# Graph network: full edge tiles with a list of tile-bin pieces in place of padded bins, and a longer gather ring

**Trace summary.** The page is one execution under the profiler, slowest core; times in us unless marked ns, Lnnn a source line. Parts: engine busy times, 40 slices in busy tenths (PEclk is TensorE's granted clock), DMA queues, the critical chain, the costliest instruction groups (busy, mean ns, idle before and its releaser), DMA issues. The chain is left out here.

```text
span 7661.1 us, 84930 instructions
## 1 busy us (share of the span) xinstructions
PE 4370.1 (57%) x18634; PEld 3348.9 (44%) x18635; DVE 3346.0 (44%) x10556; ACT 987.8 (13%) x2474; POOL 5051.4 (66%) x5585
## 2 busy tenths in 40 slices
PE   5765455555555559655555555553555555555555
PEld 3433344444333335433333333342555555555555
DVE  8894444455322223322222222223555555555555
ACT  4532000000000016100000000000111111111112
POOL 0004777777777750577777777773777777777772
PEclk8766555555555559655555555555555555555556
DMA  6324111111111149311111111116111111111112
GB/s 212 162 117 139 23 26 26 26 25 26 25 26 26 26 76 375 137 26 26 26 26 26 26 26 26 26 26 31 29 28 29 29 28 29 28 28 28 29 28 18
DMA packets 242317, 402.16 MB, mean 52 GB/s; under 512 B 134665, under 2 KB 136279, under 8 KB 216925
## 3 DMA queue, kind: packets, MB, share of 16 engines
q0 software_dynamic: 158720, 170.37, 13.3%
q1 hardware_dynamic: 82344, 225.26, 8.4%
q10 hardware_dynamic: 948, 3.44, 0.1%
HBM read 186.22 MB, written 212.51 MB: 52 GB/s over the span
## 5 line engine op out<-in xcount | busy, mean ns | idle before, releaser
L554 POOL DMA_INDIRECT ring<-message_table,idxr x3328 | 3229.6, 970 | 950.5 <-issue 786.6
L563 PE MATMUL ps<-ring,ohr 128*128 128x64 f32 x6656 | 2237.9, 444 | 1953.3 <-DMA ring<-message_table,idxr 1930.3
L563 PEld LDWEIGHTS ps<-ring,ohr 128*128 128x128 f32 x6656 | 1659.0, 312 | 2535.1 <-issue 2531.9
L576 DVE TENSOR_SCALAR ohr<-cst,arena 128x128 f32<-128x128 f32 x3328 | 891.2, 352 | 2946.7 <-PE ps L563 2946.4
L1507 POOL DMA_INDIRECT ring<-node_rows,wbuf x1632 | 1665.5, 1021 | 465.7 <-issue 396.2
L1453 PE MATMUL ps<-ring,ohr 128*128 x4032 | 925.2, 421 | 93.9 <-DVE ohr L1192 93.9
L1453 PEld LDWEIGHTS ps<-ring,ohr 128*128 128x128 f32 x4032 | 878.9, 330 | 163.0 <-issue 163.0
L1444 PE MATMUL ps<-identb,wbuf 128*16 128x128 bf16 x2016 | 257.2, 309 | 881.1 <-DVE wbuf L1184 881.1
L552 POOL TENSOR_TENSOR tick<-tick 1x1 f32<-1x1 f32 x416 | 76.1, 183 | 957.7 <-DMA message_table<-arena 950.6
L1220 DVE TENSOR_TENSOR arena<-arena,ps 128x65 f32 x2016 | 449.2, 223 | 521.5 <-issue 245.9
L538 ACT COPY idxr<-arena 128x8 int32<-128x8 int32 (+1 forms) x416 | 81.9, 197 | 4041.7 <-PE ps L563 4041.7
(11 more groups left out here) (221 smaller groups left out, 1776.9 us busy)
## 6 DMA issues: line engine op xcount, KB each, us to landing
message_table<-arena SPq DMA_DIRECT2D x74, 1056.0 KB, 4.0
message_table<-arena SPq DMA_DIRECT2D x74, 1024.0 KB, 3.9
ring<-message_table,idxr POOLq DMA_INDIRECT x3328, 2.4
ring<-node_rows,wbuf POOLq DMA_INDIRECT x1632, 2.5
message_table<-x2w SPq DMA_DIRECT2D x24, 1056.0 KB, 5.1
message_table<-ohr SPq DMA_DIRECT2D x24, 1024.0 KB, 5.3
wbuf<-in_L_gnn_W SPq DMA_DIRECT2D x4, 1040.0 KB, 10.2
node_rows<-x2w SPq DMA_DIRECT2D x1, 1788.5 KB, 24.0
```

The costliest lines, as they stand in the source:

```text
L554: nc.gpsimd.indirect_dma_start(payr[:, k, 0:D], None, table, bass.IndirectOffsetOnAxis(ap=idxr[:, k:k + 1], axis=0),).then_inc(slot[k], 16)
L563: ins = pe.matmul(ps[:, bass.ds(at[k - h * HALF] * D, D)], ohr[:, k, :], payr[:, k, 0:D], start=False, stop=False, skip_group_check=True)
L576: ins = nc.vector.tensor_scalar(ohr[:, k, :], iota, lo_f[:, bass.ds(i * U + k, 1)], norm[:, bass.ds(i * U + k, 1)], ALU.is_equal, ALU.mult)
```

**Old kernel.**

- time, median of three: 7664.33 us (7658.7 to 7666.49)
- profiled execution's own time: 7663.32 us
- its span: 7661.1 us
- busy: TensorE matmul / weight load: 4370.1 us (57%) / 3348.9 us (44%)
- busy: VectorE, ScalarE, GpSimd: 3346.0 us (44%), 987.8 us (13%), 5051.4 us (66%)
- granted TensorE clock, mean: 0.544
- first gather starts: 652.61 us

**Task.**

```python
def _rgcn_layer(x, src, dst, edge_type, W, Wl):      # 65 types, W: 65 x 64 x 64
    xw = jnp.einsum('nd,rdh->rnh', x, W)
    msg = xw[edge_type, src]
    key = dst * r + edge_type
    cnt = segment_sum(ones, key)
    norm = 1.0 / jnp.maximum(cnt[key], 1.0)
    agg = segment_sum(msg * norm[:, None], dst)
    return relu(agg + x @ Wl)

h = _rgcn_layer(_rgcn_layer(x, src, dst, type, W1, Wl1), src, dst, type, W2, Wl2)
x = layernorm(x + h)
x = layernorm(x + gat(x, edges, W, a, merge))   # 8 heads; softmax sums over the edges of a source
```

**Patch.** Bins are no longer counted or padded. The sorted edges are cut into full tiles (1612 with edges, 1616 gathered in each layer), and a list of 1664 pieces, one for each pair of a tile and a bin that share edges, tells TensorE which slot and which bin to take. The list is worked out after the sort: VectorE counts first nodes below each bin's end, TensorE sums the masks and picks nodes and weights of each piece's tile with one-hot matrices. The ring of both layers has 64 slots (16 before), GpSimd reads its indices from where the sort left them, SyncE counts the tiles that have landed, and GpSimd's batches are unrolled. The first table has 12 halves before the sort's first turn (32 before) and one and two halves in turn after a turn (one before).

```diff
-HALF = U // 2
+NT1 = 1616
+NK1 = 208
+NI1 = GB * NK1          # 1664 pieces, GB = 8 in a group
+PIECES = NI1 // 4
...
-        BEFORE = 32
+        BEFORE = 12
+        def halves_by(m):
+            return BEFORE + m + m // 2
...
-        def gather_rows(pool, l):
-            @passes(pool, NJ)
-            def _(i):
-                for h in range(2):
-                    wait(pool, ready[h], i + (GATHERED[l] + 1))
-                    wait(pool, pool_ticks, i * 2 + (h + 2 * GATHERED[l]))
-                    nc.gpsimd.tensor_tensor(tick[:, 0:1], tick[:, 1:2], tick[:, 2:3], ALU.add).then_inc(pool_ticks, 1)
-                    for k in range(h * HALF, (h + 1) * HALF):
-                        nc.gpsimd.indirect_dma_start(
-                            payr[:, k, 0:D], None, table, bass.IndirectOffsetOnAxis(ap=idxr[:, k:k + 1], axis=0),
-                        ).then_inc(slot[k], 16)
+        def gather_messages(pool, l):
+            for n in range(NT1 // GB):
+                wait(pool, tiles_in[l], (n + 1) * GB - U)
+                if n == RB // GB:
+                    pool.wait_ge(piece_plan_ready, 1)
+                if n >= RB // GB:
+                    need = nc.values_load_multi_w_load_instructions(
+                        at_need1[0:1, n - RB // GB:n - RB // GB + 1], engines=[pool.engine], min_val=1, max_val=NK1)[1]
+                    pool.wait_ge(groups_summed[l], need[0])
+                wait(pool, pool_ticks, l * (NT1 // GB) + n)
+                nc.gpsimd.tensor_tensor(tick[:, 0:1], tick[:, 1:2], tick[:, 2:3], ALU.add).then_inc(pool_ticks, 1)
+                for t in range(n * GB, n * GB + GB):
+                    nc.gpsimd.indirect_dma_start(
+                        ring[:, t % RB * D:t % RB * D + D], None, table, bass.IndirectOffsetOnAxis(ap=idx1[:, t:t + 1], axis=0),
+                    ).then_inc(slot[t % U], 16)
+
+        def confirm_tiles(sp, l, n):
+            @passes(sp, n // U)
+            def _(i):
+                for k in range(U):
+                    sp.wait_ge(slot[k], i * 16 + 16 * (GATHERED[l] + 1)).then_inc(tiles_in[l], 1)
+
+        def weigh_group(dve, l, j, h):
+            wait(dve, groups_summed[l], j - 1)
+            for k in range(GB):
+                ins = nc.vector.tensor_scalar(ohr[:, h * GB + k, :], iota, rel[:, bass.ds(j * GB + k, 1)],
+                                              weight[:, bass.ds(j * GB + k, 1)], ALU.is_equal, ALU.mult)
+            ins.then_inc(weighed[l], 1)
+
-        def sum_half(pe, l, i, h):
-            wait(pe, weighed[h], i + (l * NJ + 1))
-            at = tile_values(pe, binrow, i, h, NB - 1)
-            for k in range(h * HALF, (h + 1) * HALF):
-                wait(pe, slot[k], i * 16 + 16 * (GATHERED[l] + 1))
-                ins = pe.matmul(ps[:, bass.ds(at[k - h * HALF] * D, D)], ohr[:, k, :], payr[:, k, 0:D],
+        def sum_group(pe, l, j, h):
+            bins = batch_values(pe, at_bin1, j, (NB - 1) * D)
+            slots = batch_values(pe, at_slot1, j, (RB - 1) * D)
+            landed = nc.values_load_multi_w_load_instructions(
+                at_landed1[0:1, bass.ds(j, 1)], engines=[pe.engine], min_val=1, max_val=NT1)[1]
+            wait(pe, weighed[l], j + 1)
+            pe.wait_ge(tiles_in[l], landed[0])
+            for k in range(GB):
+                ins = pe.matmul(ps[:, bass.ds(bins[k], D)], ohr[:, h * GB + k, :], ring[:, bass.ds(slots[k], D)],
                                 start=False, stop=False, skip_group_check=True)
-            ins.then_inc(used[h], 1)
+            ins.then_inc(groups_summed[l], 1)
...
-            @passes(dve, NB + 1)
-            def _(b):
-                count_bin(b, before)
...
-            place_tiles()
...
+            node = work_a
+            ...
+            link(V.tensor_copy(node_parts[0], node))
+            link(V.tensor_tensor(node_parts[1], node, node_parts[0], ALU.subtract))
...
+            link(V.tensor_scalar(rows_y[0:NB, :], near1[0:NB, :], next_bin[0:NB, :], 0.0, ALU.is_lt, ALU.add, accum_out=firsts1))
+            ...
+            V.tensor_scalar(piece_mask[0:NB, :], tile_no[0:NB, :], steps1, None, ALU.is_ge).then_inc(piece_masks_ready, 1)
...
+            for c in range(4):
+                dve.wait_ge(pieces_counted, c + 2)
+                ...
+                for h in holding1(c):
+                    wait(dve, piece_choice_used, made - 3)
+                    V.tensor_scalar(piece_choice[made % 4], tiles, lane, float(P * h), ALU.subtract, ALU.is_equal).then_inc(piece_choice_made, 1)
+                    made += 1
+                if c:
+                    take_nodes(c - 1)
+            take_nodes(3)
+            dve.wait_ge(pieces_taken, 4).then_inc(piece_plan_ready, 1)
...
             for m in range(WEIGHTS):
                 turn_blocks(pe, m)
-                multiply(pe, 0, BEFORE + m, BEFORE + m + 1)
+                multiply(pe, 0, halves_by(m), halves_by(m + 1))
...
+            for c in range(4):
+                ...
+                for h in holding1(c):
+                    pe.wait_ge(piece_choice_made, made + 1)
+                    for k in range(2):
+                        pe.matmul(chosen_nodes(c), node_parts[k][:, h * P:h * P + P], piece_choice[made % 4], ...)
+                    for k in range(3):
+                        ins = pe.matmul(chosen_weights(c), weight_parts[k][:, h * P:h * P + P], piece_choice[made % 4], ...)
...
         def _(pool):
             pool.wait_ge(pads_written, 1)
             wait_table(pool, 0)
-            gather_rows(pool, 0)
+            pool.wait_ge(fields_ready, 1)
+            gather_messages(pool, 0)
             wait_table(pool, 1)
-            gather_rows(pool, 1)
+            pool.wait_ge(plan_ready, 1)
+            gather_messages(pool, 1)
```

More of the change, by code:

```diff
@@ L33 @@
 TOP = 1 << 18
-assert CB * P >= E + NB * P and FULL + 1 + NB <= CB
 TC = 352
@@ L55 @@
 assert NI >= -(-E // P) + NW - 1 and NT >= NI - NW + 1
+assert NT1 % U == 0 and NT1 >= -(-E // P) and NI1 == NT1 + NB - 1 and NI1 == CB
 def passes(eng, n):
@@ L82, in there @@
     return not isinstance(i, int) or 0 <= i * per + u < n
[L85 to L94, removed]
 def wait(eng, s, n):
@@ L100, in wait @@
         eng.wait_ge(s, n)
-C_ID, C_TRI, C_ONE, C_IOTA, C_IOB, C_W = 0, 128, 256, 384, 512, 512 + 50
-C_SIGN = C_W + 1
+C_ID, C_IOTA = 0, 128
+C_SIGN = 256
 C_LANE = C_SIGN + 1
-C_FILL = C_LANE + 1
-C_EDGE = C_FILL + NB + 1
+C_NEXT = C_LANE + 1
+C_EDGE = C_NEXT + 1
 C_T = C_EDGE + 12
@@ L235, in gnn_program @@
         step_masks = [t[:, 0:NI // 2].bitcast(BF16) for t in (rows_y, cols_x, cols_y, element)]
-        need_masks = [bin_of[:, 208 * g:208 * g + NT // GB] for g in range(4)]
+        need_masks = [need_area[:, 208 * g:208 * g + NT // GB] for g in range(4)]
         dst_word = work_b.bitcast(I32)
@@ L243, in gnn_program @@
         choice = [rows_x.bitcast(BF16)[:, wd * k:wd * k + wd] for k in range(4)]
+        carve(3 * CB // 2 + 256 - (off[0] - tail))
+        made1 = arena[:, tail:off[0]].bitcast(BF16)
+        halves = lambda t: [t.bitcast(BF16)[:, CB * k:CB * k + CB] for k in range(2)]
+        node_parts = [made1[:, CB * k:CB * k + CB] for k in range(2)]
+        weight_parts = [made1[:, 2 * CB:3 * CB], halves(work_b)[1], halves(work_a)[0]]
+        piece_mask, need_mask1 = halves(work_b)[0], made1[:, 3 * CB:3 * CB + NT1 // GB]
+        near1, rel, weight = work_a, lo_f, norm
+        piece_choice = [halves(work_a)[1][:, PIECES * k:PIECES * k + PIECES] for k in range(4)]
+        piece_bin = [type_words[:, 2 * PIECES + PIECES * k:3 * PIECES + PIECES * k] for k in range(2)]
+        piece_tile = [type_words.bitcast(I32)[:, PIECES * k:PIECES * k + PIECES] for k in range(2)]
         zacc = arena.rearrange("p (b z) -> p b z", z=ZW)
@@ L271, in gnn_program @@
         v = sem("v_chain")
[L272 to L278, removed]
+        piece_masks_ready = sem("piece_masks_ready")
+        pieces_counted = sem("pieces_counted")
+        piece_choice_made = sem("piece_choice_made")
+        piece_choice_used = sem("piece_choice_used")
+        weights_split = sem("weights_split")
+        pieces_taken = sem("pieces_taken")
+        piece_weights_taken = sem("piece_weights_taken")
+        piece_plan_ready = sem("piece_plan_ready")
         pads2_written = sem("pads2_written")
@@ L316, in gnn_program @@
         residual_loaded = sem("residual_loaded")
-        tiles_in = sem("tiles_in")
+        tiles_in = [sem(f"tiles_in{k}") for k in range(3)]
         windows_made = sem("windows_made")
@@ L342, in gnn_program @@
         slot = [sem(f"slot_dma{k}") for k in range(U)]
[L343 to L347, removed]
+        weighed = [sem(f"groups_weighed{l}") for l in range(2)]
+        groups_summed = [sem(f"groups_summed{l}") for l in range(2)]
+        GATHERED = [l * (NT1 // U) for l in range(3)]
         rows_in = sem("rows_in")
@@ L472, in sources @@
             if m >= FINAL:
```

(119 more changed lines are left out.)

204 lines of the change are left out of this document (77 added, 127 removed).

**Outcome.** Change in run time: -2.5%.

The kernel now takes 7469.81 us (median of four runs, 7461.21 to 7480.61) against 7661.93 us for the kernel before beside them: a ratio of 0.975, 95% interval 0.9733 to 0.9766. The prediction said 7443 us, 27 us less.

What follows compares the result with a forecast made beforehand. GpSimd's gathers were taken to set the pace in both message layers, at 1.26 us a tile. From 7664 us, 121 for fewer tiles and 100 for an earlier first gather were subtracted, giving 7443 us, range 7395 to 7505.

Steps and rivals of the forecast that it cites:

- The first gather: Ahead of the first layer: without VectorE's 50 bin counts the sort starts about 120 us earlier, the first gather 100 us earlier.
- the smaller head start of the table: First table on TensorE: 12 halves ahead instead of 32; 23 more during the sort take 80 us, so the sort sometimes waits.
- I therefore keep 1.26 us a tile and count tiles: Both message layers' gathers on GpSimd: 1664 tiles become 1616 in each, 96 fewer in all, saving 121 us.
- The 64 slots: Message layers' ring: GpSimd's idle time is nearly all issue, not waits for TensorE, so 64 slots instead of 16 give nothing.
- The piece plan: Behind the first table: some 50 us on VectorE and TensorE, hidden while 64 tiles (81 us) are gathered without it.
- The register reads on TensorE: Both layers: 17 reads per eight pieces instead of 8; at 11.7 us a group TensorE sets the pace, about 8100 us.

**Why the prediction came close, and where it was wrong.**

The kernel became faster by 2.5% for two reasons: the first gather starts 120.7 us earlier, and the gathers of the two message layers, 96 fewer, took 61 us less. The forecast was 100 and 121 us. That the total is only 27 us off is in part luck: a gain of 60 us that did not come was offset by 21 us more ahead of the first gather and by smaller differences that were not forecast.

**The first gather, forecast 100 us earlier: right in kind, 21 us too small.** VectorE no longer counts bins ahead of the sort. With the 50 counts put back alone the sort started at 128.5 us instead of 21.0, the first gather at 627.6 instead of 531.9, and the kernel took 7556 instead of 7470 us. The forecast that the smaller head start of the table would hold up the sort was right: the first turn waited 12.3 us, and the sort, which started 121 us earlier, ended only 106 us earlier. What the forecast put at nothing is the way from the sort's end to the first gather: 17 halves of the table are left there instead of 20, and it shrank from 107 to 93 us, which gave back what the waits had cost. The table's new order was needed for both: with 32 halves ahead of the first turn and one half after each turn, put back alone, the first turn waited 82.6 us, the way behind the sort was 107 us again, the first gather started at 610.4 us, and the kernel took 7532 us.

**"I therefore keep 1.26 us a tile and count tiles", 121 us: this step failed, by half.** The gathers of the two layers became 61 us shorter, not 121. In the second layer 48 tiles fewer saved 51.6 us (1.257 us a tile became 1.263). In the first they saved 9 us, because a tile went from 1.304 to 1.337 us. One price for both layers hid that VectorE sorts the edges for the attention layer during the first one, in bursts of a few microseconds behind each group's one-hot matrices, and that a gather under the sort's two-input instructions ends only 0.8 to 0.9 us behind a boundary between two of them. The change moved these bursts within the gathers (median start from 0.33 to 0.85 us after a gather's start), and the delay rose from 59 to 109 us over 110 bursts. Which part of the change moved them was not tested; with the bin counts or the old table order put back, the first layer's gathers still took 2158 and 2159 us.

Whether the place of the bursts makes the loss was tested by moving them. A fill, a write of zeros on VectorE that nobody reads, ahead of each group's matrices leaves the burst right behind the matrices: the first layer's gathers took 2138 us with a fill of 0.55 us and 2148 us with one of 1.02 us, instead of 2160. The first gave back 22 us and not all, as 14 bursts then began within 0.15 us of a gather's start and cost 1.29 us each. In the kernel before, too, the bursts follow the matrices directly, and for the longest bursts the delay was the start within the gather plus 1.33 us in both kernels. An estimate for all 110 bursts of the changed kernel, from the delays at the same starts in the other kernels without a fill behind the matrices, gives 0.94 us a burst, against 0.99 measured and 0.53 before; so the start explains nearly all of the loss. A fill of 0.62 us between the matrices and the burst removed it altogether (gathers 2102 us, the kernel 7432 us), and so did fills of 0.33 and 0.91 us (2106 and 2102 us), wherever the bursts then began: held gathers could end one instruction earlier. This is a remedy of another kind, and why it works is open.

**The 64 slots, said to give nothing by themselves: misjudged for the new scheme.** For the padded tiles it rests on the page before, where GpSimd's idle time ahead of its gathers is put down to issue (786.6 of 950.5 us) and none of it to TensorE; no run gave that kernel 64 slots. With pieces, a group that ends one batch of tiles also reaches into the next, and with the rings of the changed kernel cut to 16 slots, alone, GpSimd waited 449 us for TensorE and the kernel took 7881 us, more than before the change. The ring is what lets the pieces pay.

**The piece plan, said to be hidden behind the first 64 tiles: right.** VectorE took the plan's last nodes at 547.6 us, while GpSimd was busy with its first 64 tiles until 623 us; GpSimd's waits in the first layer name neither the plan nor TensorE.

**The register reads on TensorE (17 instead of 8 a group), given as the way to be slower at 8100 us: did not come.** TensorE waits for landed tiles nearly all of its idle time (2564.6 of 2571.8 us), and the second layer's gathers keep 1.26 us a tile. The price was also too low: 416 groups at 11.7 us are 4867 us, 808 more than 3232 tiles at 1.256 us, so that the sum would have been 8250 us.

The rest of the difference between 7443 and 7470 us is small: the stretch of the second table and that ahead of the attention layer's gathers, 4.6 and 6.3 us shorter, and the attention layer's gathers, 12 us longer, whose time differs by up to 24 us from one kernel's profile to the next.

**What to carry to other kernels.**

Before fewer tiles are multiplied by a mean time per tile, split the mean by what else runs beside them: over the two stretches of gathers the mean before was 1.28 us, 1.30 beside a sort and 1.26 without it, and only the second could be counted on. Work on an engine that is off the critical path still has a price if it holds up the engine that is on it, and that price can hang on a few tenths of a microsecond of phase, which any change of the waits moves. A deeper ring that promises nothing for the old scheme can be what the new one stands on, so a change of several parts is priced part by part in its own setting.

**What the runs showed of the hardware.**

Gathers that GpSimd prepares were held by VectorE's two-input instructions: under bursts of four such instructions of 128x832 (1.02 us each) a gather of 0.94 us took up to 2.85 us and ended, as the held gathers of the other bursts of that size, 0.8 to 0.9 us behind the end of an instruction. The one-hot matrices, instructions with one tensor input of 128x128, did not show this: in the changed kernel 356 gathers that lay under them alone were 0.01 us longer on average than 0.945 us, 249 that lay under the sort's two-input instructions alone 0.35 us. The Trainium skill, page "SBUF — State Buffer", section "Who interferes with whom", says that a VectorE instruction with two SBUF inputs contends with a GpSimd instruction that reads SBUF. The trace agrees in that gathers were longer under such instructions and held until one of them had ended (0.35 us on average, 0.8 to 0.9 us behind the end).

Not expected was what happens at the boundary inside a pair of the sort's instructions, where no wait stands. In bursts of 128x832 that follow the one-hot matrices directly it was passed over: in the changed kernel all 14 held gathers ended 2.75 to 2.77 us after the burst's start, behind the pair, though all had begun by 0.44 us into the burst. With a write of zeros of 0.33 to 0.91 us between the matrices and the burst it was used by every held gather that had begun in time: 28 that began up to 0.66 us into the burst ended at 1.85 us, 12 that began at 0.97 to 1.10 us at 2.77 us. No run tells why.
